# A two-layer decoder on one core: the channel attention's splits stored as the nine rows of a strip, the first weights in two transfers, and a new order of the instructions

**Profiler page.** One profiled execution on the slowest core, in us unless ns is written; L12 is line 12 of the kernel. 1 busy time (PEld: TensorE's weight loads), 2 busy tenths in 40 slices (PEclk: granted clock), 3 DMA queues, 4 the chain that ended last, 5 costly groups with the idle time before them and its releaser, 6 DMA issues.

```text
span 1001.4 us, 22879 instructions
## 1 busy us (share of the span) xinstructions
PE 899.0 (90%) x8757; PEld 632.4 (63%) x8757; DVE 654.1 (65%) x1643; ACT 678.6 (68%) x1949; POOL 250.9 (25%) x481
## 2 busy tenths in 40 slices
PE   5998899997967597895899999999999999999996
PEld 5996669984755454453555557665755755577775
DVE  6767686668699765667587778773637645464642
ACT  4667796657542583566677787787797788874642
POOL 0000115000317033143314105532213311233232
PEclk9999999999978797799899999999999999999998
DMA  3000000002000103001010000101000100000000
GB/s 102 1 1 1 2 2 2 1 1 72 14 16 11 37 12 111 1 7 36 14 31 19 20 7 18 26 7 37 12 2 12 33 1 2 1 2 7 7 7 11
DMA packets 20668, 17.63 MB, mean 18 GB/s; under 512 B 11152, under 2 KB 19472, under 8 KB 19728
## 3 DMA queue, kind: packets, MB, share of 16 engines
q1 hardware_dynamic: 20560, 16.16, 5.7%
HBM read 12.75 MB, written 3.41 MB: 16 GB/s over the span
## 4 chain that ended last, share of the span: by engine, by line
PE 64%; DVE 16%; ACT 9%; SPq 3%; issue 3%; DMA 2%; POOL 2%; POOLq 0%; DVEq 0%; ACTq 0%
PE ps_T L931 12%; PE ps_T L949 7%; PE ps_T L966 6%; ACT scores L1209 6%; PE ps_T L1143 5%; PE ps_T L1131 5%; PE ps_T L1098 5%; PE ps_T L975 4%; PE ps_T L1076 3%; PE ps_T L1083 2%; DVE least L1468 2%; PE ps_T L946 2%; DVE k_by_head L1434 1%; ACT scores L1233 1%; PE ps_T L958 1%
## 5 line engine op out<-in xcount | busy, mean ns | idle before, releaser
L1275 POOL TENSOR_TENSOR statistics<-statistics,epsilon 128x1 f32<-128x1 f32 x128 | 29.6, 231 | 702.2 <-DVE statistics L1364 702.1
L1233 ACT ACTIVATE scores<-ps_T 128x512 f32<-128x512 f32 x256 | 135.8, 605 | 57.4 <-PE ps_T L1083 56.7
L1209 ACT ACTIVATE scores<-ps_T,least 128x128 f32<-128x128 f32 x512 | 138.8, 404 | 19.5 <-DVE least L1468 19.3
L1213 ACT COPY weightsT<-ps_T 128x512 f32<-128x512 f32 x192 | 105.9, 625 | 27.7 <-PE ps_T L966 27.6
L966 PE MATMUL ps_T<-weights,scores 128*128 128x128 f32 x768 | 111.2, 284 | 8.8 <-ACT scores L1209 6.9
L1434 DVE TENSOR_TENSOR k_by_head<-kT,weights 128x512 f32<-128x512 f32 x96 | 65.8, 699 | 80.5 <-PE ps_T L949 39.3
L949 PE MATMUL ps_T<-k_by_head,qT 64*128 64x512 f32 x384 | 110.1, 651 | 1.2 <-DVE positions L1552 0.6
L966 PEld LDWEIGHTS ps_T<-weights,scores 128*128 128x128 f32 x768 | 87.7, 145 | 30.4 <-issue 16.8
L1199 ACT COPY positions<-ps_T 128x512 f32<-128x512 f32 x128 | 74.9, 585 | 46.1 <-PE ps_T L931 46.1
L1209 ACT ACTIVATE scores<-scores,least 128x128 f32<-128x128 f32 x256 | 79.2, 397 | 9.7 <-DVE least L1468 9.2
L1468 DVE TENSOR_REDUCE least<-ps_T 128x4 f32<-128x512 f32 x128 | 81.5, 679 | 6.3 <-PE ps_T L949 4.0
(11 more groups left out here) (219 smaller groups left out, 1746.8 us busy)
## 6 DMA issues: line engine op xcount, KB each, us to landing
positions<-q_rows SPq DMA_DIRECT2D x72, 32.0 KB
positions<-in_experts SPq DMA_DIRECT2D x1, 2048.0 KB, 8.1
q_rows<-positions SPq DMA_DIRECT2D x32, 48.0 KB, 2.1
positions<-k_rows SPq DMA_DIRECT2D x48, 32.0 KB
positions<-in_weights SPq DMA_DIRECT2D x1, 1271.5 KB, 6.0
x<-in_x SPq DMA_DIRECT2D x8, 128.0 KB, 4.5
positions<-in_ctx SPq DMA_DIRECT2D x8, 128.0 KB, 2.2
positions<-in_mask SPq DMA_DIRECT2D x8, 128.0 KB, 2.5
```

The lines of the kernel that those rows point to most:

```text
L1209: ins = A(dst[:, S * x:S * x + S], src[:, S * x:S * x + S], ACT.Exp, scale=-1.0, bias=least[:, n, 4 * bank + x:4 * bank + x + 1])
L1213: ins = nc.scalar.copy(ET[:, slot["ET", (s, i[0])], 512 * i[1]:512 * i[1] + 512], o[:])
L1233: ins = A(Sb[:, slot["S", (s, i)], 512 * b:512 * b + 512], o[:], ACT.Exp)
```

**Timings so far.**

| | before |
|---|---|
| median of 3 runs | 1004.63 us (1002.16 to 1007.41) |
| profiled execution, time and span | 1003.18 us, 1001.4 us |
| busy PE, DVE, ACT, POOL | 899.0, 654.1, 678.6, 250.9 us |
| mean granted TensorE clock | 0.954 |
| 10 to 25 us: PE busy, clock | 11.12 us, 0.89 |
| 200 to 300 us: PE busy, clock | 82.58 us, 0.91 |
| 300 to 400 us: PE busy, clock | 74.47 us, 0.82 |
| 400 to 500 us: PE busy, clock | 82.48 us, 0.89 |
| 500 to 900 us: PE busy in each 100 us | 93.86, 98.45, 98.36, 97.76 us, clock 1.00 |
| 950 us to the end (51 us): PE busy, clock | 40.75 us, 0.94 |
| DMA over the span | 17.63 MB in 20668 packets |

**Computes.**

```python
def reference(x, ctx, mask, ...):
    # L: 16 heads of 8, content scores plus two position terms (query x position key, key x position query)
    # R: retention of x on ctx        F: feed-forward on weights and activations quantised to 4 bits in blocks of 16
    ...
    x = _layernorm(x + _L1_attn_ref(x, L1_attn_w_qkv, L1_attn_w_out), axis=-1)      # A
    x = _layernorm(x + _L1_xattn_ref(ctx, ctx, x, mask, ...), axis=-1)              # X: 16 heads on ctx, with the mask
    x = _layernorm(x + _L1_ffn_ref(x, ...), axis=-1)                                # M: 16 heads; E: 8 experts, one chosen
    return x

def _L1_attn_ref(x, w_qkv, w_out):                 # A: every one of 64 channels is a head of width 1
    b, n, _ = x.shape
    h = DIM_HEADS                                  # 64
    qkv = jnp.einsum('bnc,fc->bnf', x, w_qkv)
    q, k, v = jnp.split(qkv, 3, axis=-1)
    q = q.transpose(0, 2, 1)[..., None]
    k = k.transpose(0, 2, 1)[..., None]
    v = v.transpose(0, 2, 1)[..., None]
    dots = jnp.einsum('bhid,bhjd->bhij', q, k) * (1.0 / jnp.sqrt(jnp.float32(h)))
    dots = jnp.where(jnp.tril(jnp.ones((n, n), dtype=bool)), dots, -jnp.inf)
    attn = jax.nn.softmax(dots, axis=-1)
    out = jnp.einsum('bhij,bhjd->bhid', attn, v)
    return jnp.einsum('bnh,ch->bnc', out[..., 0].transpose(0, 2, 1), w_out)
```

**Modification.** It has four parts.

- The DRAM tensors take the layout of the nine rows: `q_rows` and `k_rows` hold, for each row, 128 channels-by-sequence of 128 tokens. The repetitions are made by the stores (three for queries, three for keys, a broadcast source where a key's part stands in several rows), the rows of ones are stored once at the start, and a pair's rows are loaded in eight transfers, one for each strip of each tensor. The key's stores become a step of their own (`kst`), and the query's stores no longer stand behind the waits that guard the loads' destination. VectorE writes the query's parts grouped by kind and then by part.
- The first weights come in two transfers: 530 columns (identity, queries' weights, relative embedding, position key's weights, head mask) ahead of x, the other columns behind the first four transfers of x. A semaphore of its own guards each part.
- TensorE waits for the second weights from A on, no longer from R.
- The scheduler gets other assumed costs, nodes for the first transfers, a later rank for quantising the feed-forward weights (`wq`, `wT`), and other `SKEW`, `HASTE`, `EARLY`: every engine's order of steps is new.

```diff
-PAIRS = [(0, 0), (1, 0), (2, 0), (0, 1), (1, 1), (0, 2)]
-ROWS = len(PAIRS) + 3
+QUERIES = [(0, 6), (6, 2), (8, 1)]
+KEYS = [(0, 3, 0), (6, 2, 1), (8, 1, 2)]
+ROWS = 9
+LOADS = 16 * 2 * RG
...
-FIRST = [("WqT", D), ("WkT", D), ("WvT", D), ("WpkT", D), ("WpqT", D), ("rel", D), ("WoT", D),
-         ("bq", 1), ("bk", 1), ("bpk", 1), ("bpq", 1), ("bvc", 1), ("bo", D),
-         ("ident", D), ("anti", D), ("hmask", H), ("kmask", 8), ("ones", D), ("turnmask", QD * RG), ("smask", 4)]
+FIRST = [("ident", D), ("WqT", D), ("rel", D), ("WpkT", D), ("bq", 1), ("bpk", 1), ("hmask", H),
+         ("WkT", D), ("anti", D), ("WpqT", D), ("WvT", D), ("WoT", D), ("bk", 1), ("bpq", 1), ("bvc", 1), ("bo", D),
+         ("kmask", 8), ("ones", D), ("turnmask", QD * RG), ("smask", 4)]
...
-SKEW = 21.6
-HASTE = [-91.8, -175.3, 49.4, -85.1, -269.5, -61.6, 259.8]
...
+SKEW = 21.1
+HASTE = [-145.6, -132.5, 38.6, -60.3, -346.9, -112.6, 311.3]
...
-    second = load("setup", "second", 0, 4.0, ("POOL", "L", "ln", OCT))
+    w0, w1, raw = (add("DMA", "setup", n, 0, at) for n, at in (("w0", 3.0), ("w1", 6.3), ("raw", 7.6)))
+    rows = [add("DMA", "setup", "x", p, 3.6 + 0.5 * p + 2.5 * (p > 3)) for p in range(NP)]
+    second = load("setup", "second", 0, 6.0, ("POOL", "L", "ln", OCT))
...
-        ks = add("POOL", "A", "ks", p, 2.4, d1)
-        d2 = add("DVE", "A", "qs", p, 4.0, d1)
-        rows = add("SP", "A", "rows", p, 9.0, ks, d2, *([("PE", "A", "dots", 16 * (p - 1) - 1)] if p > 1 else []),
+        ks = add("POOL", "A", "ks", p, 3.3, d1)
+        d2 = add("DVE", "A", "qs", p, 4.2, d1)
+        kst = add("SP", "A", "kst", p, 1.7, ks)
+        sent = add("SP", "A", "rows", p, 8.5, kst, d2, *([("PE", "A", "dots", 16 * (p - 1) - 1)] if p > 1 else []),
...
-        return -1.0
+        return 1.5 if k in ("wq", "wT", "bo") else -1.0
...
-        qpart, kpart = (part(3 * m // 2).bitcast(BF16).rearrange("p (s f) -> p s f", s=3) for m in (n, S))
+        qpart, kpart = (part(3 * m // 2).bitcast(BF16) for m in (n, S))
+        qsplits, qparts = qpart.rearrange("p (n x) -> p n x", n=6), qpart.rearrange("p (m s x) -> p s m x", m=2, s=3)
+        kpart = kpart.rearrange("p (s x) -> p s x", s=3)
...
-            sp.dma_start(wt1[:], t["weights1"]).then_inc(loaded1, 16)
+            n0 = c1["WkT"][0]
+            sp.dma_start(wt1[:, 0:n0], t["weights1"][:, 0:n0]).then_inc(loaded0, 16)
             for p in range(4):
                 sp.dma_start(X[:, 2 * p:2 * p + 2, :], rows("x", p)).then_inc(x_loaded[p], 16)
+            sp.dma_start(wt1[:, n0:n1], t["weights1"][:, n0:n1]).then_inc(loaded1, 16)
             sp.dma_start(raw, t["raw"]).then_inc(loaded3, 16)
             for p in range(4, NP):
                 sp.dma_start(X[:, 2 * p:2 * p + 2, :], rows("x", p)).then_inc(x_loaded[p], 16)
             sp.dma_start(cb[:], t["consts_bf16"]).then_inc(loadedb, 16)
+            for h in range(2):
+                sp.dma_start(t["k_rows"][h][3:6], t["ones_rows"]).then_inc(ones_stored, 16)
...
+                elif k == "kst":
+                    h = p % 2
+                    rows_of = t["k_rows"][h].rearrange("n g x -> g n x")
+                    if p > 1:
+                        sp.wait_ge(qk_rows_loaded[h], LOADS * (p // 2))
+                    for due in sigs["ksplit_ready"].due(sp, ("A", "ks", p)):
+                        sp.wait_ge(*due)
+                    for row, n, split in KEYS:
+                        sp.dma_start(rows_of[:, row:row + n], kpart[:, split:split + 1].to_broadcast([128, n, S])).then_inc(k_stored, 16)
                 else:
                     h = p % 2
-                    q, k = t["q_rows"][h], t["k_rows"][h]
+                    rows_of = t["q_rows"][h].rearrange("n g x -> g n x")
+                    for due in sigs["qsplit_ready"].due(sp, ("A", "qs", p)):
+                        sp.wait_ge(*due)
+                    for row, n in QUERIES:
+                        sp.dma_start(rows_of[:, row:row + n], qsplits[:, 0:n]).then_inc(q_stored, 16)
                     if p > 1:
                         for due in T.filled(sp, ("A", "dots", (16 * (p - 1) - 1, 1))):
                             sp.wait_ge(*due)
                     for due in sigs["x_ready"].due(sp, ("L", "ln", OCT + 4), ("L", "ln", OCT + 5)):
                         sp.wait_ge(*due)
-                    for due in sigs["ksplit_ready"].due(sp, ("A", "ks", p)):
-                        sp.wait_ge(*due)
-                    for j in range(2):
-                        sp.dma_start(k.rearrange("s c (j x) -> j c s x", j=2)[j], kpart[C * j:C * j + C]).then_inc(split_stored, 16)
-                    for due in sigs["qsplit_ready"].due(sp, ("A", "qs", p)):
-                        sp.wait_ge(*due)
-                    for j in range(2):
-                        for m in range(2):
-                            sp.dma_start(q[:, C * m:C * m + C].rearrange("s c (j x) -> j c s x", j=2)[j],
-                                         qpart[C * j:C * j + C, :, S * m:S * m + S]).then_inc(split_stored, 16)
-                    passed[0] += 96
-                    sp.wait_ge(split_stored, passed[0])
-                    q = q.rearrange("s (r c) f -> r s (c f)", c=CR)
-                    k = k.rearrange("s (r c) f -> r s (c f)", c=CR)
-                    for row, (a, b) in enumerate(PAIRS):
-                        sp.dma_start(QR[h][row:128:32], q[0:RG, a]).then_inc(qk_rows_loaded[h], 16)
-                        sp.dma_start(KR[h][row:128:32], k[:, b]).then_inc(qk_rows_loaded[h], 16)
-                    for a in range(3):
-                        row = len(PAIRS) + a
-                        sp.dma_start(QR[h][row:128:32], q[RG:2 * RG, a]).then_inc(qk_rows_loaded[h], 16)
-                        sp.dma_start(KR[h][row:128:32], t["ones_rows"]).then_inc(qk_rows_loaded[h], 16)
+                    if not p:
+                        sp.wait_ge(ones_stored, 32)
+                    for rows_of, dst, sem_, n in ((t["k_rows"][h], KR[h], k_stored, 48 * (p + 1)), (t["q_rows"][h], QR[h], q_stored, 48 * (p + 1))):
+                        sp.wait_ge(sem_, n)
+                        src = rows_of.rearrange("n (j r c) x -> r n j (c x)", j=2, r=RG)
+                        for r in range(RG):
+                            sp.dma_start(dst[32 * r:32 * r + ROWS].rearrange("n (j f) -> n j f", j=2), src[r]).then_inc(qk_rows_loaded[h], 16)
...
-                    pe.wait_ge(loaded1, 16)
+                    pe.wait_ge(loaded0, 16)
+                    if k != "rel" and k != "pos" or i:
+                        pe.wait_ge(loaded1, 16)
...
-                if s in "RAXME" and not loads2:
+                if s in "AXME" and not loads2:
...
+                        if s == "L" and k == "k":
+                            pe.wait_ge(loaded1, 16)
...
-                            pe.wait_ge(qk_rows_loaded[p % 2], 16 * 2 * ROWS * (p // 2 + 1))
+                            pe.wait_ge(qk_rows_loaded[p % 2], LOADS * (p // 2 + 1))
...
-                                r, f = 32 * strip, 2 * S * (c + n) + S * (i // US % 2)
+                                r, f = 32 * strip, S * (CR * (i // US % 2) + c + n)
...
-                        pool.wait_ge(split_stored, 96 * i)
+                        pool.wait_ge(k_stored, 48 * i)
...
-                    link(v.tensor_copy(qpart[:, 0], QM))
-                    link(v.tensor_tensor(AR, QM, qpart[:, 0], ALU.subtract))
-                    link(v.tensor_copy(qpart[:, 1], AR))
-                    link(v.tensor_tensor(AR, AR, qpart[:, 1], ALU.subtract))
-                    v.tensor_copy(qpart[:, 2], AR).then_inc(sigs["qsplit_ready"].next(step), 1)
+                    QM2, AR2 = (x.rearrange("p (m x) -> p m x", m=2) for x in (QM, AR))
+                    link(v.tensor_copy(qparts[:, 0], QM2))
+                    link(v.tensor_tensor(AR2, QM2, qparts[:, 0], ALU.subtract))
+                    link(v.tensor_copy(qparts[:, 1], AR2))
+                    link(v.tensor_tensor(AR2, AR2, qparts[:, 1], ALU.subtract))
+                    v.tensor_copy(qparts[:, 2], AR2).then_inc(sigs["qsplit_ready"].next(step), 1)
...
-            dve.wait_ge(loaded1, 16)
+            dve.wait_ge(loaded0, 16)
...
-              "ones_rows": np.ones((RG, CR * 2 * S), bf),
+              "ones_rows": np.ones((3, 2 * C, S), bf),
...
-    t["q_rows"] = nc.dram_tensor("q_rows", (2, 3, 2 * C, 2 * S), BF16).ap()
-    t["k_rows"] = nc.dram_tensor("k_rows", (2, 3, C, 2 * S), BF16).ap()
+    t["q_rows"] = nc.dram_tensor("q_rows", (2, ROWS, 2 * C, S), BF16).ap()
+    t["k_rows"] = nc.dram_tensor("k_rows", (2, ROWS, 2 * C, S), BF16).ap()
```

More of the change, by code:

```diff
@@ L62 @@
 COUNTS = {"dots": 0.47, "apv": 1.5, "pv": 1.5, "tr": 0.9}
-SKEW = 21.6
-HASTE = [-91.8, -175.3, 49.4, -85.1, -269.5, -61.6, 259.8]
-EARLY = [[-189.9, 85.5, -281.3, -25.9, -16, -17.2, 51.2, -20.4],
[6 rows of a table removed]
+SKEW = 21.1
+HASTE = [-145.6, -132.5, 38.6, -60.3, -346.9, -112.6, 311.3]
+EARLY = [[-220.4, 42.2, -274.8, -26.7, 2.4, 22.8, 26.4, 7.6],
```

(39 more changed lines are left out.)

**Estimate beforehand.** TensorE was taken to set the time where work is dense, with gaps at the start and A's entry; 4 (start) + 12 (A's entry) + 2 (clock) = 18 us off 1004.6 gave 986.6, rounded to 986.5 us, range 973 to 1001.

**After the run.** Faster: a run takes 3.9% less time than it did.

The kernel after the change takes 965.07 us (median of 4 runs, 961.61 to 966.3), beside 1003.39 us before on the same chip: a ratio of 0.9611 (95% interval 0.9565 to 0.9658), some 39 us faster where 18 were forecast. Measured once more against another set of runs of before it was 0.9573 (0.9530 to 0.9616).

The account below looks back on a forecast made before the run.

Parts of the forecast that it names:

- A's entry: From the query's first store to first scores: 16.8 us becomes 11.5; about 16 us of TensorE's waits vanish, 12 us net.
- The term of 4.2 us for the load issues: At the entry of A, issuing eight loads takes 4.2 us, where 18 load issues took 9.5.
- the 3.3 us for the last loads' landing: At the entry of A, the last load lands 3.3 us after the issues, the same as before.
- The 2 us for the stores' landing: At the entry of A, the wait until the query's stores landed takes 2 us, where 1.5 passed before.
- the quarter that was to come back as waits on VectorE: Of about 16 us of vanished waits at A's entry, a quarter may return as waits on VectorE, leaving 12 us net.
- The start: First transposes and feed-forward weights' quantising: x some 2 us earlier, the 1.42 us wait moved behind urgent work; 4 us in all.
- The new order: Every engine's order could open gaps from 500 to 900 us or leave work to the end: 20 us lost, 1007 us; slower 0.08.
- The clock: Between 300 and 500 us, at granted clocks of 0.82 and 0.89, fewer gaps should give back another 2 us.

Follow-up runs that it names:

- run 86: Not a run's label but a count: by 25 us TensorE had run 86 matmuls with the first weights in one transfer, 77 in the kernel after; that kernel measured 966.3 us.

**Why the prediction was right in direction and wrong in size.**

The change made the kernel 39 us faster. The main cause is two parts of like weight that add up: fewer and earlier transfers of A's rows, about 17 us, and the new order of steps, about 14 us alone and about 20 beside the other parts; the looser wait for the second weights gives about 7. Alone against the kernel before, the new transfers (the split of the first weights among them) measured a ratio of 0.9826, the new order 0.9857 and the looser wait 0.9932. The three gains sum to 0.0385, give or take 0.008, and the whole change measured 0.9611 and once more 0.9573. The sum is good to some 8 us and no better: with the old order and the new transfers, the looser wait changed nothing that the runs could see (0.9821 with it, 0.9826 without). The prediction counted the first part, took the second for a risk and left the third out.

**A's entry: right.** The step: eight loads and three stores in place of 18 and four make the way from the query's parts to the first scores 5.3 us shorter, and 12 us of TensorE's waits at the first three pairs go for good. Measured at the second pair: 16.8 us became 12.3, 4.5 less. The term of 4.2 us for the load issues was too small (a load of 72 KB took 0.78 us to issue, one of 32 KB 0.52, so eight took 6.2 us), and so was the 3.3 us for the last loads' landing (4.5). The 2 us for the stores' landing was too large, as the keys' loads are issued meanwhile. With the new transfers alone TensorE's waits for A's rows fell from 20.2 to 3.4 us and the kernel by 17.5 us: the quarter that was to come back as waits on VectorE did not (those waits stayed at 7.2 and 6.3 us). That this is nearly the 18 us of the whole forecast is in part luck, as 4 of these were the start's, which gave nothing. In the whole change the waits for rows fell less, to 7.5 us. The Trainium skill, "DMA: Bandwidth & Descriptors", Rules for kernel authors, says to coalesce many small transfers, since under 64 KB one pays mostly overhead; the trace agrees for the issue, as 2.25 times the bytes cost 1.5 times the time.

**The start: wrong.** The step: a third of the weights' bytes ahead of x and quantising moved later were to save 4 us. With the first weights in one transfer again the new kernel took 966.3 us, as good as the 965.07 with two, if only to within 7 us. The trace is sharper: the first matmul came 1.5 us later, but the projections behind it 1 us earlier, since the split holds the keys' weights back to 8.80 us, and by 25 us TensorE had run 86 matmuls in place of 77 (78 in the kernel before). The first transposes of x did come 2.4 us earlier, as forecast, in the new order; in the old one, whose first step needs the third transfer of x, the split brought them from 6.51 to 6.09 us only. Quantising was hardly moved out of the way: VectorE begins it at 10.29 us, where its data land, and TensorE's wait of 1.42 us for it gave way to one of 3.0 us for the position queries (`pos_query`), which VectorE makes behind the first part of it.

**The wait for the second weights: missed.** The looser wait was in the diff and a wait of 5.1 us in the trace of before, under "issue", and the prediction has no term for it. Loosened alone in the kernel before it was worth 6.8 us (997.4 us); put back into the kernel after it cost 6.6 us by the medians (971.84 beside 965.23) and 11 by the ratios. The work that had to wait was the beginning of R. From 246.0 to 250.3 us of the kernel before, TensorE and ScalarE did nothing and VectorE was busy for 2.0 us; with the looser wait alone A's first store moved forward by 5.8 us.

**The new order: taken for a risk alone.** This is the step that failed most. The prediction had it that from 500 to 900 us nothing could be won, which fits (from 500 us on TensorE idles 24 us before and 21 after), and that the order could only open gaps: its gain stood in the sum at nothing, without a reason. With the old transfers and waits the new order took 989.73 us, 14 us less than before by the ratio (8 to 21). It took TensorE's idle time from 60.5 to 43.2 us between 200 and 500 us, where waits on VectorE went: for quantised activations from 7.2 to 2.3 us, and one of 6.3 us for the keys laid out by head (`k_by_head`). Ahead of that idle time fell from 17.5 to 12.3 us, where an earlier first matmul (5.2 us in place of 6.5) and a lost wait of 4.1 us on ScalarE count; behind 500 us it rose by 3.4. The gap was in sight: between 200 and 500 us 60.5 us of idle time stood against 25 of waits for transfers. The sum looked only at the idle time that a transfer ended. Shown is that the order carries these 14 us and where TensorE idled less. Which moved step did which part was not tried. The risk was real too, if for another order: the new ranks on the old costs and nodes took 1047.11 us, 43 us more than before. A figure for both was at hand in the kernels' own tables, off the chip: the scheduler's list ends at 926.1 us for the kernel before, at 915.3 for the new order and at 976.5 for that mixture. Its 10.9 us mix new costs with the new order, but their sign and size would have put the order among the gains.

**The clock: right in sign, its size not shown.** 2 us were expected from fuller stretches. The clock from 200 to 500 us rose from 0.87 to 0.94, and the sum of all matmul time fell by 4.9 us between one execution of each kernel. Two executions of one kernel differ by more: 911.3 and 897.6 us.

**The range.** It left 13.5 us below the forecast, while the text let the order lose 20 us. The same 20 us as a possible gain, to 966.5 us, would nearly have held the result.

**What to carry to other kernels.**

Where a statically ordered kernel changes its order together with its transfers, price the idle time of the limiting engine that no transfer ends, and let the order win part of it as well as lose: here 60.5 us of idle time stood in one stretch, only 25 of them before transfers, and the two causes added up within what the runs can tell. Where the program has a scheduler, ask it for its own finish time before and after; here it had the sign of both new orders that were run. Match every wait that the diff loosens with the trace's gap at that step, also when its releaser reads "issue". And a transfer split to start an engine sooner is worth what the first long run of work gains, not what the first instruction gains: here 1.5 us at the first matmul were a loss of 1 us twenty matmuls on. And do not carry ranks of a list scheduler over to other costs and edges unmeasured: these ranks took the old kernel to 0.9857 of its time with the costs and nodes that they came with, and to 1.0433 without them.

**What the runs showed of the hardware.**

- The stores write runs of 256 bytes in both kernels, now for each of nine rows: packets under 512 bytes rose from 11152 to 17344 and bytes written from 3.41 to 5.18 MB. The Trainium skill, "DMA: Bandwidth & Descriptors", Specifications, names 512 bytes as the least transfer for full rate. No run here compares runs of bytes on both sides of that. What the traces show is that at 256 bytes a query's store of 192 KB lands in 2.3 us, and one of 48 KB before in 2.1.
- One program's time varies with the granted clock by more than the transfers at the start are worth: with the wait for the second weights put back into the kernel after, one execution had a mean clock of 0.958 and a span of 978.9 us, another, on another chip, 0.972 and 965.2 us, with TensorE idle for 67.6 us in both (busy 911.3 and 897.6).
